# Gathering x[src] in edge order during the histogram, and one pair row in place of two in the first edge layer

### What is the reference?

```python
row, col = edge_index                     # edge_index = stack([src, dst]); dst is sorted
msg = concatenate([x[row], edge_attr], axis=1)
h = elu(msg @ W1a + b1a) @ W1b + b1b
agg = segment_sum(h, col, n) / maximum(counts, 1)[:, None]
z = concatenate([x, agg], axis=1)
x = layernorm(x + elu(z @ W2a + b2a) @ W2b + b2b)
```

### Which lines change?

A new DRAM table of 12500 rows by 256 columns is filled during the histogram. For each of 25 groups SyncE loads the edge attributes into the right half of a buffer, GpSimd gathers x[src] tile by tile into the left half, in given edge order, and SyncE stores the whole rows. There are two such buffers. In the first edge layer one gather by edge number fetches both halves.

```diff
+        pair_tab = dram("pair_tab", (E, 2 * D))
+        pair = [sb(f"pair{u}", [P, J, 2 * D]) for u in range(2)]
...
+        PAIRS = -(-E // GR)
+        def pair_tiles(g):
+            return [(j, min(P, E - g * GR - j * P)) for j in range(J) if g * GR + j * P < E]
+        def landed_tiles(g):
+            return 16 * sum(len(pair_tiles(n)) for n in range(g % 2, g + 1, 2))
+        def attr_parts(g):
+            return [(0, J, P)] if (g + 1) * GR <= E else [(j, j + 1, n) for j, n in pair_tiles(g)]
+        def attr_landed(g):
+            return 16 * sum(len(attr_parts(n)) for n in range(g % 2, g + 1, 2))
...
+                def load_attr(g):                       # SyncE
+                    if g >= 2:
+                        sp.wait_ge(pair_out[g % 2], attr_landed(g - 2))
+                    for a0, a1, n in attr_parts(g):
+                        at = g * GR + a0 * P
+                        sp.dma_start(pair[g % 2][0:n, a0:a1, D:2 * D],
+                                     a["edge_attr"][at:at + (a1 - a0) * n, :].rearrange("(j p) d -> p j d", p=n)).then_inc(attr_in[g % 2], 16)
+                def store_pair(g):
+                    landed(sp, fetched[g % 2], landed_tiles(g))
+                    sp.wait_ge(attr_in[g % 2], attr_landed(g))
+                    for a0, a1, n in attr_parts(g):
+                        at = g * GR + a0 * P
+                        sp.dma_start(pair_tab[at:at + (a1 - a0) * n, :].rearrange("(j p) d -> p j d", p=n),
+                                     pair[g % 2][0:n, a0:a1, :]).then_inc(pair_out[g % 2], 16)
+                def hist(i):
+                    staged(i, PAIRS, load_attr)
+                    staged(i - 1, PAIRS, store_pair)
...
+                def fetch(g):                           # GpSimd
+                    if g >= 2:
+                        pool.wait_ge(pair_out[g % 2], attr_landed(g - 2))
+                    for j, n in pair_tiles(g):
+                        t = g * J + j
+                        nc.gpsimd.indirect_dma_start(pair[g % 2][0:n, j, 0:D], None, a["x"],
+                                                     bass.IndirectOffsetOnAxis(ap=ix[0:n, IX_SRC, t:t + 1], axis=0)).then_inc(fetched[g % 2].sem, 16)
...
-                follow(table=table, rank=rank, dense=dense)
+                follow(hist=lambda i: staged(i, PAIRS, fetch), table=table, rank=rank, dense=dense)
...
-                            nc.gpsimd.indirect_dma_start(xs[u][:, j, :], None, a["x"], at_index(IX_SRC, g + EDGE0, j)).then_inc(src_in[u].sem, 16)
-                            nc.gpsimd.indirect_dma_start(ea[u][:, j, :], None, a["edge_attr"], at_index(IX_EDGE, g + EDGE0, j)).then_inc(src_in[u].sem, 16)
+                            nc.gpsimd.indirect_dma_start(pair[u][:, j, :], None, pair_tab, at_index(IX_EDGE, g + EDGE0, j)).then_inc(src_in[u].sem, 16)
...
-                            nc.tensor.transpose(TA[:, spans[j]], xs[u][:, j, :], ident[:, :])
-                            last = nc.tensor.transpose(TB[:, spans[j]], ea[u][:, j, :], ident[:, :])
+                            nc.tensor.transpose(TA[:, spans[j]], pair[u][:, j, 0:D], ident[:, :])
+                            last = nc.tensor.transpose(TB[:, spans[j]], pair[u][:, j, D:2 * D], ident[:, :])
```

More of the change, by code:

```diff
@@ L479, in build @@
         rows_in, x_in, xt_in, o1 = ph.sems(2), ph.sems(3), ph.sems(4), ph.sems(3)
-        noted, stored = gat_a, sca_a
+        attr_in, pair_out = ph.sems(2), ph.sems(2)
+        noted, stored, fetched = gat_a, sca_a, gat_b
+        PAIRS = -(-E // GR)
[7 more added lines that the diff above has]
+            return 16 * sum(len(attr_parts(n)) for n in range(g % 2, g + 1, 2))
         def hot_tile(n):
@@ L590, in _ @@
                 load_xt(1)
-                follow(table=table, dense=dense, rank=lambda at: quarters(at, first=((0, rows),)))
+                follow(hist=hist, table=table, dense=dense, rank=lambda at: quarters(at, first=((0, rows),)))
                 for u in range(3):
                     sp.wait_ge(o1[u], 16 * ((NG + 2 - u) // 3))
+                for g in range(PAIRS - 2, PAIRS):
+                    sp.wait_ge(pair_out[g % 2], attr_landed(g))
             @block.gpsimd
@@ L940, in build @@
             noted[u].end(32 * J * ((EG + 1 - u) // 2))
+            fetched[u].end(landed_tiles(PAIRS - 1 - (PAIRS - 1 - u) % 2))
         for s in stored:
@@ L1873, in first_edges @@
             per = 16 * J
-            xs, ea = x2N
             xd = [r2N[0], r2N[1], big[:, 14, :].rearrange("p (j d) -> p j d", j=J)]
@@ L1947, in turn_src @@
                         u = g % 2
-                        after2(pe, src_in, g, 2 * per)
+                        after2(pe, src_in, g, per)
                         after(pe, src_c, g - 1)
@@ L2250, in first_edges @@
                 n = (EGR + 1 - u) // 2
-                src_in[u].end(2 * per * n)
+                src_in[u].end(per * n)
                 dst_in[u].end(per * n)
```

### What does the profiler show before the change?

The page is one execution under the profiler, slowest core; times in us unless marked ns, Lnnn a source line. Parts: engine busy times, 40 slices in busy tenths (PEclk is TensorE's granted clock), DMA queues, the critical chain, the costliest instruction groups (busy, mean ns, idle before and its releaser), DMA issues. The chain is left out here.

```text
span 4355.3 us, 59893 instructions
## 1 busy us (share of the span) xinstructions
PE 3485.5 (80%) x14981; PEld 2182.1 (50%) x14981; DVE 3379.4 (78%) x10735; ACT 2372.6 (54%) x4868; POOL 2918.5 (67%) x2639
## 2 busy tenths in 40 slices
PE   5688888837775666599979999999699779687984
PEld 3466666614443556444435555555344368564331
DVE  6888888847876888665547888888688779797985
ACT  2498888813443677432337777777133346222752
POOL 1378888757773788677737888888577644362547
PEclk9999999969998888799989999999899889898997
DMA  3244444433332666444433434443344279684873
GB/s 87 87 146 146 138 137 142 138 93 102 104 104 68 203 209 205 142 124 146 139 114 104 134 127 130 132 134 115 103 126 133 94 218 273 150 196 134 280 238 117
DMA packets 463650, 621.83 MB, mean 143 GB/s; under 512 B 71541, under 2 KB 220204, under 8 KB 463308
## 3 DMA queue, kind: packets, MB, share of 16 engines
q1 hardware_dynamic: 402700, 534.09, 39.0%
q0 software_dynamic: 54912, 83.37, 8.8%
q10 hardware_dynamic: 5696, 0.55, 0.1%
HBM read 402.95 MB, written 218.46 MB: 143 GB/s over the span
## 5 line engine op out<-in xcount | busy, mean ns | idle before, releaser
L1196 PE MATMUL ps<-big,Whh 128*128 128x512 f32 x1176 | 538.0, 594 | 0.4 <-ACT big L1401 0.4
L1616 PE MATMUL ps<-big,We 128*128 128x512 f32 x800 | 355.6, 598 | 8.3 <-DVE big L1766 4.1
L1196 PEld LDWEIGHTS ps<-big,Whh 128*128 128x128 f32 x1176 | 213.3, 191 | 214.6 <-issue 211.8
L1229 POOL TENSOR_TENSOR big<-big 128x512 f32<-128x512 f32 x196 | 247.9, 1284 | 70.9 <-ACT big L1223 70.9
L605 POOL DMA_INDIRECT me<-node_tab,ix x208 | 238.7, 1147 | 70.8 <-issue 48.5
L612 POOL DMA_INDIRECT meta<-me,rank_ix x208 | 224.2, 1078 | 63.1 <-issue 60.9
L1766 DVE SCALAR_TENSOR_TENSOR big<-r2N,zN 128x512 f32<-128x512 f32 x400 | 253.9, 686 | 9.7 <-ACT zN L1677 5.6
L1214 DVE SCALAR_TENSOR_TENSOR big<-ps,bhh,hid 128x512 f32<-128x512 f32 x196 | 146.5, 747 | 141.3 <-ACT hid L1207 137.5
L1616 PEld LDWEIGHTS ps<-big,We 128*128 128x128 f32 x800 | 150.8, 191 | 195.1 <-issue 189.0
L689 PE MATMUL ps<-big,hotrow 128*128 128x256 f32 x832 | 201.7, 398 | 21.5 <-ACT hotrow L747 11.4
L1239 POOL TENSOR_TENSOR big<-big 128x512 f32<-128x512 f32 x98 | 141.5, 1464 | 109.1 <-DVE big L1234 109.1
(11 more groups left out here) (437 smaller groups left out, 10960.7 us busy)
## 6 DMA issues: line engine op xcount, KB each, us to landing
xN<-x_tab SPq DMA_DIRECT2D x196, 256.0 KB, 3.3
h_tab<-yN SPq DMA_DIRECT2D x124, 256.0 KB, 2.3
krow<-key_row SPq DMA_DIRECT2D x100, 256.5 KB, 4.2
agg<-in_xt SPq DMA_DIRECT2D x98, 256.0 KB, 3.4
big<-x_tab SPq DMA_DIRECT2D x98, 256.0 KB, 3.1
x_tab<-hid SPq DMA_DIRECT2D x98, 256.0 KB, 3.5
agg<-x_tab SPq DMA_DIRECT2D x98, 256.0 KB, 2.8
x_tab<-zN SPq DMA_DIRECT2D x98, 256.0 KB, 2.0
```

Source lines behind the costliest of these rows:

```text
L1196: last = nc.tensor.matmul(bank[:, :], Whh[:, l, c * D:(c + 1) * D], h, start=True, stop=not both)
L1229: nc.gpsimd.tensor_tensor(self.d[u], h[u], self.n[u], SUB).then_inc(self.dd, 1)
L1616: last = nc.tensor.matmul(MS[:, :], We[:, l * NTYPE + t, :], masked[g % 2][:, t, :], start=(t == 0), stop=(t == NTYPE - 1))
```

### What were the times without the change?

| | |
|---|---|
| time, median of three | 4357.0 us (4352.5 to 4360.54) |
| span of the profiled execution | 4355.3 us |
| busy: PE, DVE, ACT, POOL | 80%, 78%, 54%, 67% of the span |
| DMA | 621.83 MB, mean 143 GB/s |
| window 100 to 120 us (histogram): DVE, PE, POOL busy | 19.93, 14.25, 4.26 of 20 us |
| same window: DMA share, GB/s | 0.24, 79 |
| window 1100 to 1200 us (first edge layer): DVE, PE, POOL busy | 80.68, 78.17, 78.97 of 100 us |

### Faster or slower?

New time over old: 1.0071, so slower.

The kernel after took 4390.25 us (median, 4388.66 to 4392.77) against 4358.77 us for the kernel before on the same chip: a ratio of 1.0071, 95% interval 1.0054 to 1.0087, slower by 31.5 us. The profiled execution after has a span of 4389.4 us, 34.1 us more than before.

What follows compares the result with a forecast made beforehand. VectorE paces the histogram, but eight fetches overfill GpSimd's 8.2 us gap and delay the power VectorE needs: 4357 + 25 (histogram) - 10 (first edge layer's fill) = 4372 us, range 4347 to 4402.

Steps and rivals of the forecast that it cites:

- 25 us lost in the histogram: Histogram: later powers cost 20 to 44 us over some 12 cycles; with some 8 us taken off, 25 us expected.
- 10 us gained in the first edge layer: First edge layer's fill: four issues fewer a group bring about 10 us back.
- its gap of about 8 us: Histogram, GpSimd: it waits 8.2 us for VectorE's variance in each 10.7 us cycle; eight fetches do not fit.
- the added loads and stores have room: Histogram: the added loads and stores go through buffers of their own; no cost was put in the sum.
- the forecast 9.9 to 11.9: Histogram, GpSimd: eight fetches per cycle, including 0.30 us of issue each, cost 9.9 to 11.9 us.
- the forecast 1.7 to 3.7: Histogram: GpSimd's power comes 1.7 to 3.7 us later in each cycle, and VectorE's next shift waits for it.
- 8 us for VectorE running ahead: End of the histogram: VectorE may run about one dense group ahead, so some 8 us come off the loss.
- The upper price: Histogram gathers: 1.19 us each in the median plus 0.30 us of issue, so eight cost 11.9 us.
- the steady part of the first edge layer: First edge layer after its fill: removing one of two source gathers, four issues a group, is off the path.
- four issues fewer are 5 us at the first group: First edge layer's fill: eight issues precede the first transposes; four fewer are 5 us at the first group.
- The later two waits of TensorE: First edge layer's fill: TensorE waited three times, 20.6 us in all; four issues fewer take most of the later two.

### Why the direction was right and two sizes were off

The forecast was 4372 us, slower by 15 us: 25 us lost in the histogram and 10 us gained in the first edge layer. The kernel took 4390.25 us, slower by 31.5 us.

- Right: GpSimd works in order, its gap of about 8 us in a cycle of two histogram steps does not hold eight gathers, and VectorE then waits for its power. **This is the main cause of the measured loss.** GpSimd's cycle went from 10.57 to 13.49 us, and VectorE waited 37.2 us for GpSimd in the histogram, which ended 36.2 us later. With the gathers replaced by plain loads of the same bytes the histogram ended only 5.5 us later than before and the kernel took 4361.46 us (ratio 1.0002); with the gathers alone, and no traffic of pairs, it ended 25.1 us later and the kernel took 4385.7 us.
- Wrong: that "the added loads and stores have room" because they go through buffers of their own. There are only two, and GpSimd waits in order for a buffer to be stored: 14.6 us in the kernel after. With four buffers and nothing else changed the histogram ended 12.9 us earlier (10.3 us counted from its first one-hot row) and the kernel took 4379.23 us. This term was missing from the sum, and it is most of what separates the forecast 25 us for the histogram from the measured 36.2.
- Near, in part by luck: the 25 us for the gathers themselves. With the buffers out of the way they cost 23.3 us. Eight of them took 10.5 us there, inside the forecast 9.9 to 11.9, and the cycle was 12.84 us, 2.3 us longer than before, inside the forecast 1.7 to 3.7. But the 25 was 20 to 44 us less 8 us for VectorE running ahead, and no run tested the 8 by itself. The upper price was read from the gathers of the edge attributes, 1.19 us in the median; the gathers of x beside them took 0.945 us, and those in the histogram 0.958 us.
- Not in the sum, and without a visible price in this kernel: a gather beside VectorE's one-hot rows lengthens them. VectorE waits for GpSimd here, and GpSimd's addition, beside which a row took 1.39 us before, now runs while VectorE waits. The rows of the histogram averaged (62.1 + 61.6) / 416 = 0.297 us after and (64.3 + 61.7) / 416 = 0.303 us before. The price shows where VectorE sets the pace: with half of the gathers and four buffers GpSimd waited 44.9 us for VectorE again, the rows averaged (70.8 + 65.4) / 416 = 0.327 us, and the histogram still took 12.6 us longer than before from its first one-hot row. About half of that, 6.4 us, is more waiting of VectorE for TensorE.
- Right: the steady part of the first edge layer does not wait for these gathers. The layer took 378.9 us between its first and last closing step, 378.7 before, though GpSimd had 82.4 us of waits for TensorE in it.
- Wrong in size: about 10 us from the shorter fill of that layer. It gave 5.1 us in the kernel after. With the histogram left as before the layer's last closing step started 3.4 us earlier, though its first gather started 1.5 us later. The step that failed is that four issues fewer are 5 us at the first group. With four, the last issue ended 4.8 us after the first began, with eight 10.3 us, but the first transpose came 10.7 us after it in place of 12.3 (10.1 us in the kernel after): 1.6 to 2.2 us. The later two waits of TensorE, 0.9 and 5.4 us before, are gone as forecast, and the rest of the gain lies there. What the first rows waited for was not tried; in the trace after the DMA engines are 0.84 busy from 965 to 970 us, and SyncE issues four loads of 256 KB of keys and inverse counts between 961.2 and 963.0 us, while the first group lands at 968.07 us.

The Trainium skill, page "SBUF — State Buffer", section "SBUF: two separate sides", says that VectorE and GpSimd contend for one pair of ports: "The shared pair is an **exclusive lock**, not a bandwidth split". The traces agree for GpSimd's addition: before the change a one-hot row took 1.39 us in place of 0.28 while that addition ran for 1.32 us. For gathers the page's section tells of GpSimd being locked out while VectorE runs in a 2-port mode. Here that is a small effect: a gather among back-to-back one-hot rows took 1.32 us at the most and 0.96 in the median, with a minimum of 0.94. What costs is the gathers' own length in GpSimd's order: eight issues of 1.3 us in a cycle where it had 8 us free.

### What carries over to other kernels?

An engine that is idle three quarters of a stage may still have no room: ask how long its longest stretch without a duty is, and what has to come out of it next, since work ahead of a small result in program order delays that result and whoever waits for it. Work moved ahead of its use needs a ring deep enough for the whole round trip, above all where the engine that waits for a free buffer has other duties behind that wait. And fewer issues shorten a stage only where the waits show that somebody waits for issuing; at a fill, see first whether the last issue or the landing comes last.

### What did the runs show of the hardware?

GpSimd's elementwise addition and VectorE's one-hot rows did not run side by side: one of these rows took 1.39 us before the change, beside an addition of 1.32 us, and 1.96 us with half of the gathers, beside the tail of a gather and an addition of 1.27 us. A gather alone beside them lengthened single rows from 0.28 to about 0.44 us. Plain traffic of 220 to 256 GB/s in the histogram, against 80 before, left these rows at their length: (35.6 + 30.0) / 210 = 0.312 us on the average from 90 to 160 us, and (34.5 + 33.6) / 219 = 0.311 us before.
